# A sort with attention woven into it, and the end of a gather loop: new dates, a new bank, a split last group

## The edit

- Sort: the beat of the attention is stretched so that it ends some 22 us ahead of the sort's planned end, not 55. A turn is dated 2.3 us ahead of the step that reads it, not 1.5. The reciprocal `scale` is dated at 1.06 of a beat, not 0.95. The two transposes of the sort's top part go to the sort's own PSUM tile and not to the attention's; the exchanges of the top part start two steps earlier and end two steps earlier.
- Loop: ScalarE copies `mx` into the output row ahead of `run`.
- End of the loop: in the last batch the one-hots of the digits are made ahead of the scans, the last sum of the experts is moved behind the mend, and the offsets' chain is interleaved with the lanes' chain.
- Token loop: its last round is peeled out of the loop, and its last group is done as two halves of eight columns with a semaphore of their own.

```diff
+        ROUNDS = NB // TB // 2 - 1
+        PARTS = ((0, 0, TB, 0), (1, 0, TB // 2, 0), (1, TB // 2, TB // 2, 1))
...
+        ps_top = [ps_sort[:, a:a + P] for a in (0, 1024)]
+        ps_off = ps_sort[:, 0:1]
...
-                plan.append((t - 1.5, "turn", turns))
+                plan.append((t - 2.3, "turn", turns))
...
-            if k == 19 and bit in (13, 6):
-                plan.append((t - 0.1, "top turn", bit // 13 ^ 1))
+            if k == 19 and bit in (17, 9):
+                plan.append((t + 0.1, "top turn", bit // 17 ^ 1))
...
-        BEAT = (t - 55.0 - BEAT0) / (PAIRS + 1)
+        BEAT = (t - 22.0 - BEAT0) / (PAIRS + 1)
...
-                                  ("root", 0, 0.75), ("scale", 0, 0.95)):
+                                  ("root", 0, 0.75), ("scale", 0, 1.06)):
...
                     pe.wait_ge(top_back, 16)
-                    pe.transpose(ps_value[:, 256:256 + P], top[:, 0, :], ident_f[:, :]).then_inc(top_turned, 1)
+                    pe.wait_ge(stepped, TURN_READ)
+                    pe.transpose(ps_top[0], top[:, 0, :], ident_f[:, :]).then_inc(top_turned, 1)
...
-                    pe.transpose(ps_value[:, 256 + P:512], top[:, 1, :], ident_f[:, :]).then_inc(top_turned, 1)
+                    pe.transpose(ps_top[1], top[:, 1, :], ident_f[:, :]).then_inc(top_turned, 1)
...
-                    if 4 <= after:
-                        top_exchange(after - 4)
+                    if 2 <= after < 16:
+                        top_exchange(after - 2)
...
-                        act.wait_ge(run_ready, n + 1)
                         act.wait_ge(orow_stored[s], j * 32 + (h * 16 + 16))
+                        act.activation(orow[:, s, :, SUM_W:ROW_W].rearrange("p t f -> p f t"),
+                                       mx[:, s, :, 1:CH + 1], ACT.Copy)
+                        act.wait_ge(run_ready, n + 1)
                         act.activation(orow[:, s, :, 0:SUM_W].rearrange("p t f -> p f t"),
-                                       run[:, s, :, 1:CH + 1], ACT.Copy)
-                        act.activation(orow[:, s, :, SUM_W:ROW_W].rearrange("p t f -> p f t"),
-                                       mx[:, s, :, 1:CH + 1], ACT.Copy).then_inc(orow_ready, 1)
+                                       run[:, s, :, 1:CH + 1], ACT.Copy).then_inc(orow_ready, 1)
...
+            def digit_one_hots(j, g):
+                dve.wait_ge(hist_mm, j * 4 + (g + 1))
+                for q in range(4):
...
+            def expert_sums(j, h):
+                dve.wait_ge(y_mm, j * 2 + (h + 2))
...
                         if not (final and g == 3):
+                            digit_one_hots(j, g)
                             own_lookup(st, n + 1, (g + 1) % GROW, j * 8 + (h * 4 + 6) if s == 0 else None)
...
+                        if final and g == 2:
+                            digit_one_hots(j, 3)
+                        if s == 1 and not (final and g == 3):
+                            expert_sums(j, h)
                         dve.wait_ge(run_ready, n + 1)
...
             V.tensor_tensor(mout[:, 0:SUM_W], mtmp[:, 0, :], mtmp[:, 1, :], ALU.add).then_inc(mend_ready, 1)
-
+            dve.wait_ge(off_mm, 2)
+            pre.step(V.tensor_copy(endT[:, 0:NB], ps_front[:, 256:384]))
+            expert_sums(BATCHES // 2 - 1, 1)
...
+            with dve.Fori(0, ROUNDS) as i:
                 tail.turn(i, 2 * TAIL)
                 for s in range(2):
...
+                    group(i, s)
+                tail.end_turn(ROUNDS)
+            for s, k0, K, later in PARTS:
+                group(ROUNDS, s, k0, K, later)
```

More of the change, by code:

```diff
@@ L411, in build @@
         tail_rows = [sem(f"tail_rows{s}") for s in range(2)]
+        tail_half = sem("tail_half")
         dve_tail = sem("dve_tail")
@@ L503, in build @@
         turned_keys = [buffers(n)[1] for n, (k, bit, at) in enumerate(EXCHANGES) if at == "to other"]
+        first_read = [n for n, (k, bit, at) in enumerate(EXCHANGES) if k == 19][0]
+        TURN_READ = 1 + sum(k != 18.5 and at != "to other" for k, bit, at in EXCHANGES[:first_read + 1])
         @block.sync
@@ L715, in _, with fetch @@
             pool.wait_ge(mend_out, 16)
-            with pool.Fori(0, NB // TB // 2) as i:
-                for s in range(2):
[L720 to L724, removed]
+            def fetch(i, s):
+                lone_wait(pool, tidx_ready, i * 2 + (s + 1))
+                for c in range(TB):
+                    arrived = tail_half if isinstance(i, int) and s == 1 and c >= TB // 2 else tail_rows[s]
+                    pool.indirect_dma_start(trow[:, s, c, :], None, rows,
+                                            bass.IndirectOffsetOnAxis(ap=tidx[:, s, c:c + 1], axis=0)
+                                            ).then_inc(arrived, 16)
+            with pool.Fori(0, ROUNDS) as i:
+                for s in range(2):
+                    fetch(i, s)
+            for s in range(2):
+                fetch(ROUNDS, s)
         @block.tensor
@@ L880, in _ @@
                 columns_of(j, j == BATCHES // 2 - 1)
-            pe.wait_ge(off_ready, 1)
-            pe.matmul(ps_sc[:, 256:257], before[:, :], rowsum[:, :], start=True, stop=True).then_inc(off_mm, 1)
             pe.wait_ge(lane_ends, 1)
@@ L888, in _ @@
             last.then_inc(lane_endsT, 1)
-            pe.wait_ge(off_ready, 2)
-            pe.transpose(ps_front[:, 256:384], end[:, :], ident_f[:, :]).then_inc(off_mm, 1)
+            pe.wait_ge(off_ready, 1)
+            pe.matmul(ps_off, before[:, :], rowsum[:, :], start=True, stop=True).then_inc(off_mm, 1)
             pe.wait_ge(lane_carry, 1)
@@ L893, in _ @@
             pe.transpose(ps_sc[:, 32:32 + SUM_W], lmax[:, 0:P], ident_f[0:SUM_W, 0:SUM_W]).then_inc(lane_carryT, 1)
+            pe.wait_ge(off_ready, 2)
+            pe.transpose(ps_front[:, 256:384], end[:, :], ident_f[:, :]).then_inc(off_mm, 1)
         @block.scalar
@@ L1020, in per_batch @@
                             activate(0)
+                        act.wait_ge(orow_stored[s], j * 32 + (h * 16 + 16))
+                        act.activation(orow[:, s, :, SUM_W:ROW_W].rearrange("p t f -> p f t"),
+                                       mx[:, s, :, 1:CH + 1], ACT.Copy)
                         act.wait_ge(run_ready, n + 1)
-                        act.wait_ge(orow_stored[s], j * 32 + (h * 16 + 16))
                         act.activation(orow[:, s, :, 0:SUM_W].rearrange("p t f -> p f t"),
-                                       run[:, s, :, 1:CH + 1], ACT.Copy)
-                        act.activation(orow[:, s, :, SUM_W:ROW_W].rearrange("p t f -> p f t"),
-                                       mx[:, s, :, 1:CH + 1], ACT.Copy).then_inc(orow_ready, 1)
+                                       run[:, s, :, 1:CH + 1], ACT.Copy).then_inc(orow_ready, 1)
                         if s == 0:
@@ L1041, in _ @@
             out_v = out.rearrange("(k p) d -> p k d", p=P)
-            with act.Fori(0, NB // TB // 2) as i:
-                for s in range(2):
[L1044 to L1058, removed]
@@ L1059, in _, with finish @@
-            for s in range(2):
-                act.wait_ge(out_stored[s], 16 + NB // TB // 2 * 16)
+            def finish(i, s, k0=0, K=TB, later=0):
+                n = i * 2 + (s + later)
+                here = slice(k0, k0 + K)
+                act.wait_ge(tail_var, n + 1)
+                act.activation(red[:, 3, here], red[:, 2, here], ACT.Sqrt).then_inc(tail_std, 1)
+                act.wait_ge(tail_sub, n + 1)
+                act.activation(gate[:, here, :], sc4[:, here, :], ACT.Exp, scale=1.0 / HD).then_inc(tail_exp, 1)
+                act.wait_ge(gate_ready, n + 1)
+                act.wait_ge(y_loaded[s], i * 16 + 16)
+                for e in range(EX - 2, EX):
+                    for k in range(k0, k0 + K):
+                        m = act.activation(gated[:, k, e, :], y_ring[:, s, k, e * D:(e + 1) * D], ACT.Copy,
+                                           scale=gate[:, k, e:e + 1])
+                m.then_inc(last_gated, 1)
+                act.wait_ge(out_ready, n + 3)
+                act.dma_start(out_v[:, bass.ds(i * (2 * TB) + (s * TB + k0), K), :], o_ring[:, s, here, :]
+                              ).then_inc(out_stored[s], 16)
@@ L1063, in _ @@
+            with act.Fori(0, ROUNDS) as i:
+                for s in range(2):
+                    finish(i, s)
+            for s, k0, K, later in PARTS:
+                finish(ROUNDS, s, k0, K, later)
+            act.wait_ge(out_stored[0], 16 + (ROUNDS + 1) * 16)
+            act.wait_ge(out_stored[1], 16 + (ROUNDS + 2) * 16)
         @block.vector
@@ L1153, in top_exchange @@
                     dve.wait_ge(top_turned, n // 7 + 1)
-                    seen = ps_value[:, 256 + n // 7 * P:256 + (n // 7 + 1) * P]
+                    seen = ps_top[n // 7]
                     moved = top_half[:, :]
@@ L1320, in _ @@
             st = Chain(dve, dve_str)
+            def digit_one_hots(j, g):
```

(143 more changed lines are left out.)

## The program it belongs to

```python
h = take(W.T, x)                                   # embedding, 64 features
n = layernorm(h)
h = h + einsum(sigmoid(einsum(n @ q_weight, n)), n)   # attention
n = layernorm(h)
g = (n @ W_gat)                                    # 16 values a token: 4 heads x 4 experts
e = leaky_relu((g*att_src).sum[src] + (g*att_dst).sum[dst])
ee = exp(e - segment_max(e, dst)[dst])             # one softmax for every destination
agg = segment_sum(g[src] * ee / segment_sum(ee, dst)[dst], dst) + b_gat
scores = layernorm(agg).mean(heads)
w = softmax(top_2(scores))                         # two experts of four
out = h + sum_e w_e * (gelu(n @ W1[e] + b1[e]) @ W2[e] + b2[e])
```

## Baseline

| what | value |
| --- | --- |
| median of three runs | 2801.43 us (2797.32 to 2803.71) |
| the profiled execution: its time, its span | 2799.21 us, 2797.7 us |
| TensorE matmul busy | 2243.6 us (80%) |
| VectorE busy | 2339.8 us (84%) |
| ScalarE busy | 971.4 us (35%) |
| GpSimd busy | 1827.8 us (65%) |
| edge gathers, line 701 | 1568 instructions, 1538.9 us busy, 477.8 us idle just before them |
| last step of the sort on VectorE ends | 555.2 us after the span's start |
| first and last edge gather | 563.27 us, 2578.76 us |
| first token fetch, last token fetch | 2603.37 us, 2769.95 us |

### Profiler output for the unedited kernel

One profiled execution on the slowest core, in us unless ns is written; L12 is line 12 of the kernel. 1 busy time (PEld: TensorE's weight loads), 2 busy tenths in 40 slices (PEclk: granted clock), 3 DMA queues, 4 the chain that ended last, 5 costly groups with the idle time before them and its releaser, 6 DMA issues. The chain is left out here.

```text
span 2797.7 us, 54238 instructions
## 1 busy us (share of the span) xinstructions
PE 2243.6 (80%) x19729; PEld 1942.1 (69%) x19729; DVE 2339.8 (84%) x5604; ACT 971.4 (35%) x1947; POOL 1827.8 (65%) x1863
## 2 busy tenths in 40 slices
PE   0776776159999999999999999999999999998000
PEld 0565665148888888888888888888888888887000
DVE  8988999968888888888888888888888888888476
ACT  3566666142233232223232322232323222322254
POOL 2533331077777777777777777777777777776674
PEclk9967777579999999999999999999999999999555
DMA  5111110122222222222222222222222222221343
GB/s 130 37 30 28 27 32 15 49 58 54 60 59 54 51 64 54 54 59 60 51 54 55 62 52 55 51 63 56 54 53 59 58 54 52 63 56 36 112 122 96
DMA packets 185643, 159.99 MB, mean 57 GB/s; under 512 B 87184, under 2 KB 164416, under 8 KB 184032
## 3 DMA queue, kind: packets, MB, share of 16 engines
q1 hardware_dynamic: 109600, 115.98, 14.0%
q0 software_dynamic: 58464, 36.86, 9.6%
q10 hardware_dynamic: 17392, 4.35, 0.7%
HBM read 100.61 MB, written 56.43 MB: 56 GB/s over the span
## 5 line engine op out<-in xcount | busy, mean ns | idle before, releaser
L701 POOL DMA_INDIRECT key_b<-node_table,src_i x1568 | 1538.9, 981 | 477.8 <-issue 477.8
L822 PE MATMUL ps_sort<-piece,work 128*128 128x256 bf16 x12288 | 1406.5, 273 | 21.5 <-DVE work L1275 21.5
L822 PEld LDWEIGHTS ps_sort<-piece,work 128*128 128x128 bf16 x12288 | 1190.2, 98 | 196.2 <-issue 64.1
L1010 ACT ACTIVATE ex<-expo 128x136 f32<-128x136 f32 x128 | 40.5, 316 | 1230.9 <-DVE expo L1354 1219.2
L679 POOL DMA_INDIRECT shared<-vocabulary_rows,ids x128 | 143.4, 1120 | 276.1 <-ACT X L940 203.2
L1374 DVE TENSOR_TENSOR shared<-iota,shared 128x1024 bf16<-128x1024 bf16 x512 | 319.5, 681 | 0.0
L822 PE MATMUL ps_att<-piece,work 128*128 128x256 bf16 x2304 | 268.6, 274 | 0.0
L1292 DVE TENSOR_TENSOR shared<-ps_sort,low_mask 128x512 f32<-128x512 f32 x256 | 164.9, 686 | 117.2 <-PE ps_att L822 88.2
L1275 DVE TENSOR_SCALAR work<-near_code 128x640 bf16<-128x640 bf16 (+1 forms) x1024 | 255.7, 321 | 0.0
L822 PEld LDWEIGHTS ps_att<-piece,work 128*128 128x128 bf16 x2304 | 224.9, 98 | 26.3
L1123 DVE TENSOR_TENSOR key_a<-key_b 128x1024 f32<-128x1024 f32 (+1 forms) x180 | 192.1, 1113 | 1.6
(11 more groups left out here) (262 smaller groups left out, 2591.0 us busy)
## 6 DMA issues: line engine op xcount, KB each, us to landing
spare<-row_codes SPq DMA_DIRECT2D x96, 320.0 KB
slot_rows<-orow SPq DMA_DIRECT2D x128, 204.0 KB, 2.0
key_b<-node_table,src_i POOLq DMA_INDIRECT x1568
expert_rows<-y_out SPq DMA_DIRECT2D x64, 256.0 KB
big<-expert_rows SPq DMA_DIRECT2D x8, 2048.0 KB, 8.0
spare<-row_codes SPq DMA_DIRECT2D x32, 256.0 KB
result<-shared ACTq DMA_DIRECT2D x8, 512.0 KB, 9.5
vocabulary_rows<-big SPq DMA_DIRECT2D x2, 1360.0 KB
```

Source lines behind the costliest of these rows:

```text
L701: pool.indirect_dma_start(grow[:, i % GROW, c, :], None, table, bass.IndirectOffsetOnAxis(ap=gidx[:, i * CH + c:i * CH + c + 1], axis=0)). ...
L822: m = pe.matmul(ps_own[s][:, c, :] if c < 4 else ps_fifth[s], onehot[:, s, l, c * P:(c + 1) * P], piece[:, k, l, :, :].rearrange("p f l -> ...
```

## Measured

The edit saved 0.99% of the run time.

The changed kernel took 2773.95 us (median of four runs, 2769.97 to 2777.2) against 2801.2 us for the kernel before on the same chips: ratio 0.9901, 95% interval 0.9889 to 0.9913. Its profiled execution has a span of 2770.0 us, 27.7 us less than the profiled one of before.

A forecast was written before the change was run, and what follows sets the result against it. Sort taken as bound by VectorE and its waits, edge loop by GpSimd's issue of gathers. 2801.4 less 15 (sort), 4.5 (loop's end) and 0.5 (last store) gave 2781 us, range 2771 to 2793 us.

The forecast's parts named there:

- A sort's saving reaches the end whole: Sort to edge loop: gathers wait only for issue from 590 us, so all the sort saves reaches the end.
- 9 us by the later reciprocal of the root: Sort: reciprocal dated roughly 1.7 us later behind its root takes 9 us off VectorE's 10.1 us of waits.
- thinner attention: Sort: attention spread more thinly, in which earlier-dated transposes were expected to shorten turn waits; no size of its own.
- 7 us at the turns: Sort: transposes dated earlier cut the 15 turn waits from 1.4 us to about 0.9 us each, 7 us less.
- The way to the other side: Sort: turns and top transposes queue behind attention on TensorE, 12 us new waits, split costs 3 us: 2812 us; slower 0.05.
- The table of node values is back in time: Sort's end: stretched attention still leaves time to bring the table back ahead of the sort's end; no size given.
- 1 us from the earlier store of the sort's top part: Sort's end: the top part's store leaves the sort's last moment, 1 us gained.
- 2 us of discount for new waits: Sort: its 17 us gain discounted to 15 us, as a VectorE that waits less meets other engines sooner.
- 4.5 us at the loop's end, by one-hots, experts' sum and offsets moved out of the mend's way: Edge loop's end: three pieces move aside, the mend still waits for its gathered row; 4.5 us gained.
- 0.5 us from the split last group: Token loop: halves start 4.6 us earlier but take about 24.4 against 19.7 us; the smaller last store may give 0.5 us.

## Looking back

### Why the prediction was right or wrong

The forecast was 2781 us with a range of 2771 to 2793 us; 2773.95 us was measured. Direction and range held. The forecast gain was 7 us too small, and its largest term had a wrong cause.

**The main cause.** The stretch of the attention made the kernel faster: with the attention ending 55 us ahead of the sort's planned end again, and every other part of the change left in, the kernel took 2791.62 us, 17.7 of the 27 us back. The attention is in the main a loop over ScalarE and TensorE with a pace of its own, on average 12.5 to 12.8 us a pair where VectorE has less to do than that, and VectorE, which takes its turn with the squares and the root of every pair, waits for it. Before, VectorE had 11.60 us of work in 12.80 us, and the sort's last 70.6 us ran with no more than the end of the last pair beside them. The stretch puts 12.54 us of VectorE's work, the sort's and the attention's, into each pair; the attention took 13.5 us longer (410.3 less 396.8), the rest of the sort 32.3 us shorter (70.6 less 38.3), and with a start 0.4 us earlier that is the 19.2 us that the sort's end gained. With the attention pushed the other way, to 90 us ahead, the average pace fell only to 12.51 us and the kernel took 2808.33 us. That the attention as a whole can't follow a shorter plan is shown by these paces. It is no fixed floor of each pair: in that kernel single turns took from 9.85 us, where TensorE's granted clock was 0.94 on average, to 15.25 us. There ScalarE waited 124.2 us for TensorE and 3.3 us for VectorE, and TensorE 85.2 us for ScalarE and 7.6 us for VectorE, so in the main those two engines set the pace; which operation among theirs could be shortened stays open.

**A sort's saving reaches the end whole: right.** The gathers of the edge loop waited for nothing but issue, and first to last they took 2015.5 us before and 2015.6 us after.

**9 us by the later reciprocal of the root: wrong cause.** VectorE's waits for the root did fall from 10.1 to 1.0 us, as the step said, but not by the date. With the date alone undone the kernel took 2776.66 us, 2.7 us more, and these waits stood at 4.7 us. With the short beat the date brought nothing: 2791.62 us with it and 2792.14 us without it, the same 36 us of waits, only in other shares among root, squares and turns. The step read each row of waits as a debt of its own. Here a wait taken away at one place showed up at the next, and only more work for VectorE inside each pair took the waits away together: with the stretch kept and the dates of reciprocal and turns undone they were 21.1 us. The stretch entered the prediction as a risk and as "thinner attention", without a term.

**7 us at the turns: too much.** A turn is a step of the sort across partitions by TensorE's transposes, which was dated 0.8 us earlier. The waits fell by 4.2 us, to 17.3 us; 7 us off 15 waits would have left 1.0 us each, not the 0.9 us that the step gave, and they came to 1.2 us. The date of the turns alone was not measurable (2773.45 us with it undone, against 2773.95 us); with the stretch kept and the old date of the turns they waited 18.8 us, and 17.7 us with the reciprocal's old date too; with the stretch undone and the new date 23.6 us, and 19.8 us with the reciprocal's old date too. So what fell here belongs in the main to the stretch. The way to the other side, that turns and the top part's transposes queue behind the stretched attention on TensorE for 12 us of new waits, didn't come about: VectorE waited less for turns and not at all for the top transposes.

**The table of node values is back in time: right.** The stretched attention, which writes that table, left time to read it back: ScalarE made the first piece from it at 516.7 to 525.6 us, over 10 us ahead of VectorE's first use at 536.3 us.

**1 us from the earlier store of the sort's top part, and 2 us of discount for new waits: both off.** From the sort's end to the first gather it took 8.0 us before and takes 6.3 to 6.4 us in every kernel with the earlier top part, 1.7 us less. The discount was of the wrong sign: the waits for the squares, for which the sum had no term, fell by 4.3 us too. Together the first gather came 20.9 us earlier, where 15 us had been forecast.

**4.5 us at the loop's end, by one-hots, experts' sum and offsets moved out of the mend's way: right.** From the last gather to the first token fetch it took 24.6 us before and 19.9 us after, 4.7 us. As forecast, what is left hangs on the gathered row of the mend, for which VectorE waits 0.86 us. This part was undone in no run; it is read from the marks, and the shares of the three are not shown.

**0.5 us from the split last group: mechanism right, store mis-sized.** The step held that two halves start 4.6 us earlier but take as much longer than the whole group's 19.7 us. They took 24.0 us (estimate 24.4 us), one behind the other, which about uses up the earlier start. But the last store with half the bytes ended the span 3.0 us after its issue, where the whole one took 4.5 us: 1.5 us in place of 0.5 us. With fetches that took 166.1 us from first to last, not 166.6 us, the token stage gained 2.2 us.

### What to carry to other kernels

Where a chain of small steps over several engines is woven into the work of one busy engine, set its spacing so that the busy engine's own work in one turn of the chain comes up to the chain's pace, and leave little of that work to run alone behind it. Compare the busy engine's work in one turn with the turn's length: 11.6 us of work in 12.8 us showed the room for the stretch, while the rows of single waits, read one by one, did not. Here moving the date of one wait without moving the chain mostly moved the wait.

### What the runs showed of the hardware

The same 1568 gathers, issue-bound in every kernel, took from 2014.1 to 2022.1 us between first and last in the profiled executions, a spread of 0.4% with no more than one wait of 0.3 us in it; so differences of 2 or 3 us in time are better read at the first gather's mark. A store issued last in the program took 3.0 us to the span's end with eight columns of 64 values in each partition and 4.5 us with sixteen. The 16 products of the attention's values took 3.62 us in a turn with a mean granted clock of 0.55 and 2.01 us in one with 0.94; the turn of ScalarE and TensorE around them took 12.91 and 9.85 us.
